# All 784 right-hand columns in the seven half products, and GpSimd's sums of x moved

## The edit

All 784 columns go through the seven half products, each 392 columns wide in place of 256, and the separate narrow products are dropped. The columns of C are put in another order, and the narrow results now come out of the half products: the first layer's, for tiles 0 to 3, after the first two products, for tiles 4 to 7 after P6, P7 and P4 (the new order is P1, P2, P6, P7, P4, P5, P3). The first routing is done for each half of the tiles by itself, so it is issued twice on half the data. GpSimd makes all four sums of x, beginning once x's first two low parts are there, S1 and S2 first, and later adds the bias. The identity is bfloat16.

```diff
-HALF = D // 2
-HALF_A = HALF
-HALVES = ((0, HALF_A), (HALF_A, M_COLS))
-R_COLS = M_COLS + ROUTED
-PAIR = 2 * ROUTED
-AHEAD = 2 * P
-LATE = M_COLS - AHEAD
+COLS = D + 2 * ROUTED
+SIDE = COLS // 2
+RIGHT = SIDE
+LEFT_OUT = D - RIGHT
+AHEAD = ROUTED + LEFT_OUT
+FOLD_HALVES = ((0, AHEAD), (AHEAD, M_COLS))
+H1, LOGITS1 = 0, ER
+H2, LOGITS2 = ROUTED, ROUTED + ER
+OUT_L = 2 * ROUTED
...
         ident = sb("ident", [P, P])
-        ident_r = sb("ident_r", [P, P], F32R)
+        ident_r = sb("ident_r", [P, P], BF16)
...
-            sp.dma_start(x_f[:, 0], xt[0]).then_inc(x_in[0], 16)
-            sp.dma_start(ar_f[:, :, :], ar).then_inc(ar_in, 16)
-            for g in range(1, GROUPS):
+            for g in X_ORDER[0:2]:
+                sp.dma_start(x_f[:, g], xt[g]).then_inc(x_in[g], 16)
+            sp.dma_start(c_f[:, :, 0:ROUTED], ar).then_inc(ar_in, 16)
+            for g in X_ORDER[2:]:
                 sp.dma_start(x_f[:, g], xt[g]).then_inc(x_in[g], 16)
...
             pool.wait_ge(m_lo_done, pieces_to(KC - 1))
             pool.wait_ge(s_lo_done, pieces_to(KC - 1))
-            for g in range(2, GROUPS):
-                pool.wait_ge(x_in[g], 16)
+            pool.wait_ge(x_lo_done, 2)
             for g in range(2):
-                nc.gpsimd.tensor_tensor(s_f[:, S1, g], x_block(1, 0)[:, g], x_block(1, 1)[:, g],
-                                        ALU.add).then_inc(s12_summed, 1)
+                pool.wait_ge(x_in[2 + g], 16)
+                nc.gpsimd.tensor_tensor(s_kept[:, S1, g], x_block(1, 0)[:, g], x_block(1, 1)[:, g],
+                                        ALU.add).then_inc(s_summed, 1)
+            pool.wait_ge(s_summed, 2)
             for g in range(2):
-                pool.wait_ge(x_in[g], 16)
-            pool.wait_ge(s12_summed, 2)
+                nc.gpsimd.tensor_tensor(s_kept[:, S2, g], s_kept[:, S1, g], x_block(0, 0)[:, g],
+                                        ALU.subtract).then_inc(s_summed, 1)
             for g in range(2):
-                nc.gpsimd.tensor_tensor(s_f[:, S2, g], s_f[:, S1, g], x_block(0, 0)[:, g],
-                                        ALU.subtract).then_inc(s12_summed, 1)
+                nc.gpsimd.tensor_tensor(s_kept[:, S3, g], x_block(0, 0)[:, g], x_block(1, 0)[:, g],
+                                        ALU.subtract).then_inc(s_summed, 1)
+            pool.wait_ge(s_summed, 4)
+            for g in range(2):
+                nc.gpsimd.tensor_tensor(x_block(0, 1)[:, g], x_block(0, 1)[:, g], s_kept[:, S2, g],
+                                        ALU.subtract).then_inc(s_summed, 1)
+
+            pool.wait_ge(bias_in, 16)
+            pool.wait_ge(left_added, 2)
+            nc.gpsimd.tensor_tensor(sums[:, 0:HALF_T, RIGHT:], sums[:, 0:HALF_T, RIGHT:],
+                                    bias_all[:, RIGHT:].unsqueeze(1).to_broadcast([P, HALF_T, LEFT_OUT]),
+                                    ALU.add).then_inc(bias_added, 1)
+            pool.wait_ge(hg_done, 4)
+            for t in range(HALF_T, TILES):
+                pool.wait_ge(c11_done, t - HALF_T + 1)
+                pool.wait_ge(left_added, t // PER_SECOND + 1)
+                nc.gpsimd.tensor_tensor(sums[:, t, :], sums[:, t, :], bias_all[:, :],
...
+            act.wait_ge(c_summed, 1)
+            c_keep(0, 0)
+            c_high(0, 0)
+            c_keep(0, 1)
+            act.wait_ge(c_summed, 2)
+            c_high(1, 0)
+            c_keep(1, 1)
+            for b in range(2, KC):
+                act.wait_ge(c_summed, b + 1)
+                c_high(b, 0)
+                c_high(b, 1)
+            for b, n in ((1, 2), (2, 3), (3, 5)):
+                act.wait_ge(c_lo_done, n)
+                c_keep(b, 0)
...
             act.wait_ge(c_summed, BLOCKS)
-            narrow_out(0)
-            narrow_out(1)
+            s_high(S2)
+            c_high(KC, 0)
+            c_high(KC, 1)
+            t_high(T2)
+            p1_out(0)
+            t_high(T3)
+            p1_out(1)
+            p1_out(2)
+            s_high(S3)
+            p1_out(3)
+            x_high(A11)
+            t_high(T4)
             s_high(S1)
-            s_high(S2)
-            narrow_out(2)
-            t_high(T2)
             t_high(T1)
-            narrow_out(3)
+            act.wait_ge(x_lo_done, 2)
+            act.wait_ge(s_summed, 8)
+            u2_out(0)
+            s_high(S4)
+            u2_out(1)
+            u2_out(2)
+            exp(1, 0, HALF_T)
+            u2_out(3)
             act.wait_ge(b2_in, 16)
             nc.scalar.copy(b2_hi[:, :], b2_f[:, :]).then_inc(b2_hi_done, 1)
...
+            for t in range(HALF_T):
+                p7_out(t)
+            hgt_high(0, 0)
...
-            for b in range(KC):
-                c_low(b)
             x_low(1)
-
-            dve.wait_ge(c_copied, 2 * KC)
-            b00, b01, b10, b11 = (c_f[:, 2 * i:2 * i + 2, l * HALF:(l + 1) * HALF] for i in range(2) for l in range(2))
-            nc.vector.tensor_tensor(t_f[:, T3], b11, b01, ALU.subtract).then_inc(t_summed, 1)
-            nc.vector.tensor_tensor(t_f[:, T1], b01, b00, ALU.subtract).then_inc(t_summed, 1)
-            dve.wait_ge(t_summed, 1)
-            nc.vector.tensor_tensor(t_f[:, T2], t_f[:, T3], b00, ALU.add).then_inc(t_summed, 1)
-            for g in range(2, GROUPS):
-                x_low(g)
-            c_low(KC)
+            c_low(0, 0, 1)
+            c_low(1, 0, 2)
+            c_low(2, 0, 3)
+            c_low(2, 1, 4)
+            c_low(3, 0, 5)
+            c_low(3, 1, 6)
+            dve.wait_ge(c_copied, 3)
+            for c in range(2):
+                nc.vector.tensor_tensor(c_f[:, 2 + c, RIGHT:], ps[:, block_banks[2 + c][1], 0:SIDE],
+                                        c_f[:, c, RIGHT:], ALU.subtract).then_inc(t_summed, 1)
+            dve.wait_ge(c_copied, 4)
+            dve.wait_ge(t_summed, 2)
+            nc.vector.tensor_tensor(t_f[T1], c_part(0, 1), c_part(0, 0), ALU.subtract).then_inc(t_summed, 1)
+            dve.wait_ge(t_summed, 3)
+            nc.vector.tensor_tensor(t_f[T2], t_f[T3], c_part(0, 0), ALU.add).then_inc(t_summed, 1)
+            c_low(KC, 0, 7)
+            c_low(KC, 1, 8)
...
+            def c00_out(t):
+                dve.wait_ge(p1_copied, t + 1)
+                dve.wait_ge(p2_summed, t + 1)
+                nc.vector.tensor_tensor(found[:, t, :], ps[:, other_banks[t], 0:SIDE], kept[:, t],
+                                        ALU.add).then_inc(c00_done, 1)
+
+            def c10_out(t):
+                dve.wait_ge(u2_copied, t + 1)
+                dve.wait_ge(p4_summed, t + 1)
+                nc.vector.tensor_tensor(found[:, HALF_T + t, :], ps[:, other_banks[t], 0:SIDE], u2_kept(t),
+                                        ALU.add).then_inc(c10_done, 1)
...
+            t_split_low(T2)
+            s_split_low(S2)
+            t_split_low(T3)
+            c00_out(0)
+            dve.wait_ge(c_copied, 6)
+            dve.wait_ge(t_summed, 4)
+            nc.vector.tensor_tensor(t_f[T4], c_part(1, 0), t_f[T2], ALU.subtract).then_inc(t_summed, 1)
+            c00_out(1)
             dve.wait_ge(expert_set, 1)
...
+            c00_out(2)
+            s_split_low(S3)
+            c00_out(3)
+            dve.wait_ge(c00_done, HALF_T)
+            settle()
+            first_logits(0, HALF_T)
+            t_split_low(T4)
+            top_two(logits, 0, HALF_T)
+            x_low(A11)
+            count_equal(0, HALF_T)
+            s_split_low(S1)
+            choose(0, HALF_T)
+            t_split_low(T1)
+            weigh(1, 0, HALF_T)
             s_split_low(S4)
...
+            gate(0, HALF_T)
...
+            gated(0, 0, H1)
+            for t in range(HALF_T):
+                c10_out(t)
+            dve.wait_ge(c10_done, HALF_T)
+            first_logits(HALF_T, TILES)
+            top_two(logits, HALF_T, TILES)
+            count_equal(HALF_T, TILES)
+            hgt_low(0, 0)
+            choose(HALF_T, TILES)
+            weigh(2, HALF_T, TILES)
+            gate(HALF_T, TILES)
+            gated(0, 1, H1)
+            c11_out(0)
+            h2_out(0)
+            hgt_low(0, 1)
+            c11_out(1)
+            c11_out(2)
+            h2_out(1)
+            left_out(0)
+            left_out(1)
+            c11_out(3)
+            h2_out(2)
+            h2_out(3)
+            logits2 = found[:, :, LOGITS2:LOGITS2 + E]
+            dve.wait_ge(h2_added, TILES // PER_SECOND)
+            top_two(logits2, 0, TILES)
+            left_out(2)
+            count_equal(0, TILES)
+            left_out(3)
+            choose(0, TILES)
+            weigh(3, 0, TILES)
+            gate(0, TILES)
+            gated(1, 0, H2)
+            gated(1, 1, H2)
+            hgt_low(1, 0)
+            hgt_low(1, 1)
...
+            def put_identity(b, h, at, a, n):
+                nc.tensor.matmul(ps[:, block_banks[b][h], at:at + n], ident_r[:, :], ident_r[:, a:a + n],
+                                 start=True, stop=False, skip_group_check=True)
```

(214 more changed lines are left out.)

454 lines of the change are left out of this document (169 added, 285 removed).

## The program it belongs to

```python
    base = jnp.einsum('btd,od->bto', x, W)
    logits = jnp.einsum('btd,ed->bte', x.astype(jnp.float32), Wr.astype(jnp.float32))
    ...
    bias = jax.nn.one_hot(tgt, E, dtype=logits.dtype) * LANG_BIAS
    ...
    logits = logits + bias[:, None, :]
    topw, topi = jax.lax.top_k(logits, TOP_K)
    weights = jax.nn.softmax(topw, axis=-1)
    ...
    h = jnp.einsum('btd,erd->bter', x, A)
    lora_out = jnp.einsum('bter,bte,eor->bto', h, gates, B)
    return base + SCALING * lora_out
...
    logits = xf @ W_router.T
    probs = jax.nn.softmax(logits, axis=-1)
    topk_p, topk_i = jax.lax.top_k(probs, TOP_K)
    topk_p = topk_p / jnp.sum(topk_p, axis=-1, keepdims=True)
    ...
    h = jnp.einsum('td,erd->ter', xf, lora_A)
    lora_out = jnp.einsum('ter,eor,te->to', h, lora_B, w) * SCALING
    base = x @ W_base.T + b_base
...
    x = x + _L0_ffn_ref(_L0_cond_ref(x, itok_B_0_7, L0_cond_W, L0_cond_Wr, L0_cond_A, L0_cond_B), L0_ffn_W_base, L0_ffn_b_base, L0_ffn_W_router, L0_ffn_lora_A, L0_ffn_lora_B)
```

## Where the time went without the edit

| what | before |
|---|---|
| time, median of three | 73.77 us |
| the profiled execution's own time | 73.84 us |
| its span in the profile | 72.1 us |
| TensorE busy | 68.3 us, 95%, 510 matmuls |
| VectorE busy | 58.2 us, 81%, 128 instructions |
| ScalarE busy | 30.0 us, 42%, 60 instructions |
| GpSimd busy | 6.9 us, 10%, 11 instructions |
| granted TensorE clock | 1.00 throughout |
| second routing on VectorE, first step to its gated values | 50.92 to 55.84 us |

### Profiler output for the unedited kernel

One profiled execution on the slowest core, in us unless ns is written; L12 is line 12 of the kernel. 1 busy time (PEld: TensorE's weight loads), 2 busy tenths in 40 slices (PEclk: granted clock), 3 DMA queues, 4 the chain that ended last, 5 costly groups with the idle time before them and its releaser, 6 DMA issues.

```text
span 72.1 us, 1314 instructions
## 1 busy us (share of the span) xinstructions
PE 68.3 (95%) x510; PEld 67.2 (93%) x510; DVE 58.2 (81%) x128; ACT 30.0 (42%) x60; POOL 6.9 (10%) x11
## 2 busy tenths in 40 slices
PE   5999999999999999999999999999999999999930
PEld 5999999999999999999999999999999999889920
DVE  1075999954999999999699979989989949899740
ACT  0640546838799669927459206400005041000000
POOL 4000000004999000000000000000000000000000
PEclk9999999999999999999999999999999999999999
DMA  0799999974000000000000000000000000078393
GB/s 0 244 364 376 372 416 427 414 299 174 0 0 0 0 0 0 9 0 0 0 5 0 0 0 9 0 0 0 0 0 5 0 0 0 0 263 310 125 362 113
DMA packets 3606, 7.72 MB, mean 107 GB/s; under 512 B 528, under 2 KB 1296, under 8 KB 3600
## 3 DMA queue, kind: packets, MB, share of 16 engines
q1 hardware_dynamic: 3312, 7.31, 26.7%
q10 hardware_dynamic: 288, 0.33, 1.3%
HBM read 5.54 MB, written 2.10 MB: 106 GB/s over the span
## 4 chain that ended last, share of the span: by engine, by line
PE 95%; DVE 1%; issue 0%
PE ps L724 27%; PE ps L642 25%; PE ps L764 18%; PE ps L703 17%; PE ps L622 4%; PE ps L759 2%; PE ps L630 1%; DVE x_f L616 1%
## 5 line engine op out<-in xcount | busy, mean ns | idle before, releaser
L703 PE MATMUL ps<-r_hi,x_hi 128*128 128x272 f32 x32 | 9.3, 290 | 0.0
L703 PE MATMUL ps<-r_hi,x_lo 128*128 128x272 f32 x32 | 9.3, 290 | 0.0
L703 PE MATMUL ps<-r_lo,x_hi 128*128 128x272 f32 x32 | 9.2, 288 | 0.0
L724 PE MATMUL ps<-t_hi,wm_hi 128*128 128x256 f32 x24 | 6.7, 280 | 0.0
L724 PE MATMUL ps<-t_hi,wm_lo 128*128 128x256 f32 x24 | 6.7, 277 | 0.0
L724 PE MATMUL ps<-t_lo,wm_hi 128*128 128x256 f32 x24 | 6.6, 277 | 0.0
L642 PE MATMUL ps<-wm_hi 128*128 128x256 f32 (+1 forms) x32 | 6.2, 322 | 0.0
L703 PEld LDWEIGHTS ps<-r_lo,x_hi 128*128 128x128 f32 x32 | 6.0, 189 | 0.0
L703 PEld LDWEIGHTS ps<-r_hi,x_hi 128*128 128x128 f32 x32 | 6.0, 188 | 0.0
L703 PEld LDWEIGHTS ps<-r_hi,x_lo 128*128 128x128 f32 x32 | 6.0, 188 | 0.0
L642 PE MATMUL ps<-wm_lo,wm_hi 128*128 128x256 f32 (+1 forms) x32 | 5.9, 311 | 0.0
(11 more groups left out here) (114 smaller groups left out, 188.0 us busy)
## 6 DMA issues: line engine op xcount, KB each, us to landing
x_f<-xt SPq DMA_DIRECT2D x4, 512.0 KB, 9.3
out<-x_f SPq DMA_DIRECT2D x7, 256.0 KB, 2.6
wm_f<-wm SPq DMA_DIRECT2D x3, 580.0 KB, 6.5
ar_f<-ar SPq DMA_DIRECT2D x1, 272.0 KB, 7.8
wm_f<-s SPq DMA_DIRECT2D x2, 128.0 KB, 3.0
turn_f<-s_late SPq DMA_DIRECT2D x1, 256.0 KB, 7.7
bias_all<-bias SPq DMA_DIRECT2D x1, 256.0 KB, 10.2
b_f<-b SPq DMA_DIRECT2D x1, 256.0 KB, 10.3
```

What stands on the lines that cost most here:

```text
L703: mm = nc.tensor.matmul(dst, x_part(x_lo if low_x else x_hi, t, k), (r_lo if low_r else r_hi)[:, k, a:b], start=(k == 0 and n == 0), stop= ...
L724: mm = nc.tensor.matmul(dst, left(low_x, t, c), right(low_r, c), start=(clears and c == 0 and n == 0), stop=(c == 1 and n == 2), skip_grou ...
```

## Expected

TensorE was taken to bound the kernel from the folding to the last product: 73.8 us minus 1.7 of its work plus 1.0 of waits, or 73.1, rounded to 73.0 us by a shorter start; range 71.6 to 74.9.

## On the chip

The kernel now needs 1.6% more time.

| | before | after |
|---|---|---|
| time, median of the four runs beside each other | 73.86 us | 75.01 us |
| ratio after to before, 95% interval | | 1.016 (1.0115 to 1.0206) |
| the profiled execution's own time | 73.84 us | 75.2 us |
| its span | 72.1 us | 73.4 us |
| second routing, first step to its gated values | 50.92 to 55.84 us | 57.11 to 62.23 us |

A forecast was written before the change was run, and what follows sets the result against it.

The forecast's parts named there:

- TensorE's work falls by 1.7 us: Folding to last product: removed matmuls 31.8 us, 168 new ones of 392 columns 30.1 us, so 1.7 us less.
- 1.0 us of waits: TensorE waiting before the transposes, for the second half's routing and the second routing; adds 1.0 us.
- S2 just in time for P2: At the start of P2, which hangs on S2: S2 estimated to be just in time, no size given.
- Waits before the transposes: Second half's routing begins only after P4; second routing, 4.9 us, must fit behind about 5.4 us of TensorE work.
- A slightly shorter start: At the kernel's start: slightly shorter, which rounds the sum of 73.1 us to 73.0.
- The way to the other side that I named: VectorE, slowed, two to three us behind, TensorE waits for S2, gates: 75.0 us; 25% for slower by over 1%.
- VectorE's own added work: On VectorE: first routing in two halves, twelve PSUM reads 392 wide where eight were 256 wide; no total given.

## Looking back

### Why the prediction was wrong

The measured time is 75.01 us, against 73.86 us before, ratio 1.016 (1.0115 to 1.0206). I had predicted 73.0 us, with 71.6 to 74.9 as the range and faster as the likeliest outcome.

**The main cause** of the slowdown is that GpSimd's eight sums of x, from 18.8 to 32.1 us, slow VectorE's operations whose inputs both lie in SBUF. Five of these (T1, T2, T2's, S2's and T3's low parts) took 9.3 us in the changed kernel and 5.1 us with the sums left out, and with them left out the kernel took 72.79 us, 1.7% faster than before. With the same eight sums made but not read it took 74.2 us: GpSimd's work alone, with hardly anyone waiting for it, costs 1.6 us (0.9 to 2.3 by the two intervals). With S3 and S4 on VectorE and GpSimd starting as x lands, so that it is done at 22.0 us, the five took 5.3 us and the kernel, with nothing left out, 72.94 us, 2.1 us less than the changed one. In the changed kernel VectorE came out of that stretch 4.6 us later, counted from the first product, than without the sums, was then busy for 18.35 of the 19 us until 52 us, and TensorE waited for it.

**TensorE's work falls by 1.7 us: right.** It was worked out from 96 narrow matmuls and 168 of 256 columns against 168 of 392. After the change a 392-column matmul starts every 0.177 us (0.179 was used). TensorE started its products at the same 22.6 us and ended 1.7 us later while losing about 3.3 us in waits and the slow starts behind them, which leaves 1.6 us saved.

**1.0 us of waits: the step that failed.** I had put TensorE's waits at 1.0 us in all. In the trace they add up to 2.9 us, 3.3 with the slow starts behind them: 0.2 before the second of the half products (P2), 0.9 before the fourth in order (P7), 1.2 before the second transposes of the first routing, 0.6 before those of the second routing. I had seen that a VectorE operation took 1.77 us beside GpSimd where it takes 1.22 alone, and named it, but put no amount of it into the sum. GpSimd went from two pairs of sums to four, and ran for 13.4 us in place of 6.3. At 45% more (1.77 against 1.22), the rows of before would already have given 2.3 us of delay on these five operations (0.45 x 5.1), before any other cause of waiting. Measured, the delay was 82% (9.34 against 5.13), 4.2 us. The trace of before also held a stronger row than the one I used: a T sum of 128x512 took 1.79 us beside GpSimd and the next one, behind it, 0.68 us.

The delay is not waited for in full. With GpSimd only started earlier the five operations still took 8.6 us, but T3's low part ended 8.7 instead of 10.3 us behind the first product, the waits fell from 2.9 to 1.5 us, and the time was 73.6 us.

**S2 just in time for P2: nearly.** It was late by 0.2 to 0.3 us. Moving the start of GpSimd's sums from behind x's low parts to the landing of x removed that wait, along with the one before the fourth product.

**Waits before the transposes: right in place, half of their cause.** I had expected the waits before the transposes of the first routing's second half and of the second routing. The second routing's wait was 0.6 us in every one of the seven kernels of this form, also where nothing slowed VectorE, so it belongs to the order of the work: the routing has to fit behind too little work of TensorE. The 1.2 us before the second transposes of the first routing were delay carried along, and vanished once the sums were left out. The 0.9 us before the fourth product, for S3's low part, I had not expected anywhere.

**A slightly shorter start: wrong.** I had rounded the sum down for it. The folding began at 4.06 and not 4.57 us, waited for the first high part of W1, and the products began at the same time as before.

**The way to the other side that I named came true.** The strongest rival was VectorE, slowed beside GpSimd and in strict order, which I had put at 75.0 us, with one chance in four for slower by over 1%. The fault was the weight. VectorE's own added work, the halved routing and the twelve wide reads of PSUM, was affordable: with S3 and S4 back on VectorE, 2.4 us more of such work, and GpSimd starting early, the kernel took 72.94 us, ratio to before 0.9875 (0.981 to 0.994).

What stays open: the 1.1% between the changed kernel and the one with unread sums contains the waiting for S2, but also a GpSimd block that began 1.7 us earlier in the traced execution, and the two were not separated there. Of the 1.6 us between that kernel and the one without sums, the traces show only 0.5 us behind the start of the products. The rest of the change, such as the bias sums on GpSimd at the end, was not tried alone.

### What to carry to other kernels

Moving an operation from VectorE to GpSimd is not free for VectorE: with S3 and S4 on GpSimd, three of VectorE's operations (the low parts of T2, S2 and T3) took 5.9 us instead of 3.2, a loss of 2.7 us, more than the 2.4 us that the two sums take on VectorE itself. Put GpSimd's work beside operations of VectorE that read PSUM, or so early that it is over before VectorE's SBUF work becomes urgent. When a change takes away the stretch in which a second engine had slack, redo that engine's schedule with the durations that it has in the new company, not those it has alone.

### What the runs showed of the hardware

The slowdown depended on the operands. Six operations with one input in PSUM took 2.49 us beside GpSimd's first sums and 0.47 us each on average, with 0.47 us also where GpSimd was idle; a 128x1024 operation on two SBUF inputs took 2.31 us beside GpSimd and 1.22 us alone. The slowing is no fixed factor: a 128x784 operation of 0.97 us took from 1.07 to 2.07 us beside GpSimd's sums, by where it fell. GpSimd pays as well: a pair of 128x512 sums took 2.55 us beside VectorE's reads of PSUM, and 3.3 to 4.3 us beside its SBUF operations. The number of instructions in a stretch shows it (8 against 17 in 11 us), the busy share does not (VectorE busy for 10.18 against 10.24 us).
